# Moving element-wise work between engines, adding scatters and a regrouped up projection in a vision transformer with routed experts

### What does this kernel compute?

```python
x = gelu(bn(conv(x, w0, 1, 1), s0, b0))
# in each of 49 regions of 12x12 pixels:
y = gelu(bn(conv(xr, wdw, 1, 1, groups=G * G * C), sdw, bdw))      # depthwise, nine taps
y = bn(conv(y, wpw, 1, 0, groups=G * G), spw, bpw); xr = y + xr
...
att = softmax(where(causal, q k^T * D ** -0.5, -inf)); h = h + (att v) W_proj + b_proj   # with rotary positions
x = h + proj(softmax(q k^T * scale) v)                             # the second attention, without mask
...
top_vals, top_idx = jax.lax.top_k(xn2 @ w_gate, TOPK)
gates = jax.nn.softmax(top_vals, axis=-1)
def body(acc, p):
    w1, bb1, w2, bb2, g = p
    h = jax.nn.gelu(xn2 @ w1 + bb1, approximate=False)
    return (acc + g[:, None] * (h @ w2 + bb2), None)
```

### Which lines change?

- The stem: the centre tap of the depthwise convolution (a plain multiply that starts the accumulation) moves from VectorE to ScalarE, in three pieces; VectorE keeps the other eight taps.
- Attention: half of the masked keys move from GpSimd to ScalarE (six activations a quarter), the masked values move from VectorE to GpSimd.
- Routing: the gates are worked out within the routing of each part of the tokens and travel in a 194th column of the sorted rows.
- Experts: the up projection runs all products over 128 rows first and then all over 64 rows, with six PSUM banks and a new order of the three pairs (`UPS = (1, 2, 0)`); each tile's result is multiplied by its gate, and scattered with addition into a table of one row per token, which the residual has been written to beforehand.
- The end: the table is copied to the output by four transfers from DRAM to DRAM; the read back and the weighted sum are gone.

```diff
@@ sync queue
             load_rows(0, 0)
+            sp.dma_start(sums[ROWS:].rearrange("(a p) e -> p a e", p=128), filler[:, :, 0:E]).then_inc(sums_set, 16)
+            sp.dma_start(sums[0:ROWS].rearrange("(b t) e -> b t e", t=NTOK), H[:]).then_inc(sums_set, 16)
             load_rows(0, 1)
...
             sp.wait_ge(y_out, 32 * TILES)
-            by_token = results[0:SLOTS].rearrange("(b t j) e -> b t j e", b=NIMG, j=TOPK)
-            for c, (s, m) in enumerate(CMB):
-                sp.dma_start(Y[:, s:s + m], by_token[:, s:s + m]).then_inc(y_back[c], 16)
-            for c, (s, m) in enumerate(CMB):
-                sp.wait_ge(combined, c + 1)
-                sp.dma_start(out[:, s:s + m, :], H[:, s:s + m, :]).then_inc(stored, 16)
+            part = ROWS // OUTS
+            for c in range(OUTS):
+                sp.dma_start(out.rearrange("b t e -> (b t) e")[c * part:(c + 1) * part], sums[c * part:(c + 1) * part]
+                             ).then_inc(stored, 16)
@@ GpSimd, attention and scatter
-                    for h in range(2):
-                        for j in range(4):
-                            last = pool.tensor_tensor(
-                                kbd[sub % 2][:, h, j, :].rearrange("p (g k) -> p g k", g=6),
-                                bc(qkT[u][:, 2 + h, :, 4 * sub + j], 1, 6),
-                                bc(headmask[:], 2, NTOK), ALU.mult)
-                    last.then_inc(kbd_ready, 1)
+                    for j in range(4):
+                        last = pool.tensor_tensor(
+                            kbd[sub % 2][:, 1, j, :].rearrange("p (g k) -> p g k", g=6),
+                            bc(qkT[u][:, 3, :, 4 * sub + j], 1, 6),
+                            bc(headmask[:], 2, NTOK), ALU.mult)
+                    last.then_inc(kbd_ready[1], 1)
+                def values(t, u, sub):
+                    n = 4 * (t + NITS * a) + sub
+                    if sub == 0:
+                        pool.wait_ge(vrep_loaded[u], 32 * (t + NITS * a - u) + 64)
+                    pool.wait_ge(o_out, n + 1)
+                    pool.sem_inc(values_turn, 1)
+                    pool.tensor_tensor(vbd[sub % 2][:], vrep[u][:, 4 * sub:4 * sub + 4, :], bc(vmask[:], 1, 4), ALU.mult
+                                       ).then_inc(v_out, 1)
+                def turn(t, u, final):
+                    for sub in range(4):
+                        values(t, u, sub)
+                        if sub < 2:
+                            keys(t, u, sub + 2)
+                        elif not final:
+                            keys(t + 1, 1 - u, sub - 2)
...
-                    pool.indirect_dma_start(results[:], bass.IndirectOffsetOnAxis(ap=dest[v % 4][:, a:a + 1], axis=0),
-                                            yt[v % 2][:, a, :], None).then_inc(y_out, 16)
+                    pool.indirect_dma_start(sums[:], bass.IndirectOffsetOnAxis(ap=dest[v % 4][:, a, 0:1], axis=0),
+                                            yt[v % 2][:, a, :], None, compute_op=ALU.add).then_inc(y_out, 16)
@@ TensorE, up projection
-                for p in range(3):
-                    pe.wait_ge(gelu_done, 3 * t + p + 2)
+                pe.wait_ge(gelu_done, 3 * t + 3)
+                for p in UPS:
+                    if p == 0 and inside(i, v + 1):
+                        pe.wait_ge(xf_done, t + 3)
                     for c in (2 * p, 2 * p + 1):
-                        pe.matmul(up_bank(v, c), w1s[u][:, 128 * c:128 * c + 128], xf[u][:, 0, :], start=True, stop=False)
+                        pe.matmul(up_bank(c), w1s[u][:, 128 * c:128 * c + 128], xf[u][:, 0, :], start=True, stop=False)
+                for p in UPS:
                     for c in (2 * p, 2 * p + 1):
                         rows = slice(64 * (c % 2), 64 * (c % 2) + 64)
-                        last = pe.matmul(up_bank(v, c), w1s[u][rows, HID + 128 * p:HID + 128 * p + 128], xf[u][rows, 1, :],
+                        last = pe.matmul(up_bank(c), w1s[u][rows, HID + 128 * p:HID + 128 * p + 128], xf[u][rows, 1, :],
                                          start=False, stop=True)
                     last.then_inc(up_mm, 1)
@@ ScalarE, stem (in gelu0) and attention
+                for j in range(3):
+                    y = slice(4 * j, 4 * j + 4)
+                    act.wait_ge(gelu0_done, 3 * n + j + 1)
+                    act.activation(acc[u][:, y], g0[u][:, y], ACT.Identity, scale=wdw[:, k % NGRP, 4:5]
+                                   ).then_inc(center_done, 1)
...
+                def keys(t, u, sub):
...
+                    act.wait_ge(s_mm, n + 1)
+                    for g in range(6):
+                        last = act.activation(kbd[sub % 2][:, 0, :, g * NTOK:(g + 1) * NTOK],
+                                              qkT[u][:, 2, :, 4 * sub:4 * sub + 4].rearrange("p s j -> p j s"),
+                                              ACT.Identity, scale=headmask[:, g:g + 1])
+                    last.then_inc(kbd_ready[0], 1)
...
+                        if sub < 1:
+                            keys(t, u, sub + 3)
+                        elif not final:
+                            keys(t + 1, 1 - u, sub - 1)
@@ VectorE, depthwise
-                dve.wait_ge(gelu0_done, 3 * (n + 1))
-                dve.wait_ge(pw_done, 3 * (n - 1) + 6)
-                for t, (tap, dy, dx) in enumerate(RECTS):
+                dve.wait_ge(center_done, 3 * (n + 1))
+                for t, (dy, dx) in enumerate(TAPS):
...
-                    if t == 0:
-                        ins = dve.tensor_scalar(o, src, w, None, ALU.mult)
-                    else:
-                        dve.wait_ge(dwtap, 8 * n + t)
-                        ins = dve.scalar_tensor_tensor(o, src, w, o, ALU.mult, ALU.add)
+                    if t:
+                        dve.wait_ge(dwtap, 7 * n + t)
+                    ins = dve.scalar_tensor_tensor(o, src, w, o, ALU.mult, ALU.add)
@@ VectorE, attention and experts
-                        if sub < 3:
-                            values(i, u, sub + 1)
-                        elif not final:
-                            values(i + u, 1 - u, 0)
...
+                for a in range(2):
+                    last = dve.tensor_scalar(yt[u][:, a], yt[u][:, a], dest[v % 4].bitcast(F32)[:, a, 1:2], None, ALU.mult)
...
-            for c, (s, m) in enumerate(CMB):
-                dve.wait_ge(y_back[c], 16)
-                for j in range(TOPK):
-                    for t in range(s, s + m):
-                        last = dve.scalar_tensor_tensor(H[:, t, :], Y[:, t, j, :], g12[:, j, t:t + 1], H[:, t, :],
-                                                        ALU.mult, ALU.add)
```

More of the change, by code:

```diff
@@ L78 @@
 DBANK = 6
+UPS = (1, 2, 0)
 PARTS = ((0, 12), (12, 14))
-CMB = [(0, 7), (7, 7), (14, 6), (20, 6)]
+ROWS = NIMG * NTOK
+OUTS = 4
 def bc(ap, dim, n):
@@ L114, in lane @@
     return 64 * (r // RH2) + C1 * (r % RH2)
-RECTS = [(4, 0, 0)] + [(3 * (dy + 1) + dx + 1, dy, dx) for dy in (-1, 0, 1) for dx in (-1, 0, 1) if dy or dx]
+TAPS = [(dy, dx) for dy in (-1, 0, 1) for dx in (-1, 0, 1) if dy or dx]
 ORDER1 = (0, 2, 1, 3)
@@ L229, in vit_tower @@
         X = sb("X", [128, NTOK, E], to=att)
-        XS = sb("XS", [128, NTOK, E + 1], to=att)
+        XS = sb("XS", [128, NTOK, E + 2], to=att)
         N = XS[:, :, 0:E]
@@ L254, in vit_tower @@
         pos = sb("pos", [128, TOPK, NTOK], I32, to=att)
-        id2 = sb("id2", [128, NTOK], I32, to=att)
-        filler = sb("filler", [128, 2, E + 1], to=att)
+        filler = sb("filler", [128, 2, E + 2], to=att)
         full = sb("full", [128, NEXP, MAXT], to=att)
@@ L268, in vit_tower @@
         fill_r = sb("fill_r", [128, NEXP], I32)
-        back = ExitStack()
-        Y = sb("Y", [128, NTOK, TOPK, E], to=back)
-        back.close()
         W1 = sb("W1", [128, NEXP, 3 * HID // 2])
         W2 = sb("W2", [128, NEXP, HC * E])
-        xt = [sb(f"xt{u}", [128, 2, E + 1]) for u in range(2)]
-        dest = [sb(f"dest{v}", [128, 2], I32) for v in range(4)]
+        xt = [sb(f"xt{u}", [128, 2, E + 2]) for u in range(2)]
+        dest = [sb(f"dest{v}", [128, 2, 2], I32) for v in range(4)]
         xf = [sb(f"xf{u}", [128, 2, ET]) for u in range(2)]
@@ L287, in vit_tower, with up_bank @@
         all_values = nc.dram_tensor("all_values", (NIMG, NTOK, E), F32).ap()
-        sorted_x = nc.dram_tensor("sorted_x", (NEXP * ECAP, E + 1), F32).ap()
-        results = nc.dram_tensor("results", (SLOTS + 2 * 128, E), F32).ap()
+        sorted_x = nc.dram_tensor("sorted_x", (NEXP * ECAP, E + 2), F32).ap()
+        sums = nc.dram_tensor("sums", (ROWS + 2 * 128, E), F32).ap()
         ps = ctx.enter_context(nc.psum_tensor("ps", [128, 8, 512], F32))
-        def up_bank(v, c):
-            return ps[:, 2 * ((v + c // 2) % 2) + c % 2, 0:ET]
+        def up_bank(c):
+            return ps[:, c, 0:ET]
         def turned(h):
-            return ps[:, 4, h * ET:(h + 1) * ET]
+            return ps[:, h, ET:2 * ET]
```

(146 more changed lines are left out.)

10 lines of the change are left out of this document (removed).

### What did one profiled run look like?

One profiled execution on the slowest core, in us unless ns is written; L12 is line 12 of the kernel. 1 busy time (PEld: TensorE's weight loads), 2 busy tenths in 40 slices (PEclk: granted clock), 3 DMA queues, 4 the chain that ended last, 5 costly groups with the idle time before them and its releaser, 6 DMA issues.

```text
span 1879.1 us, 33460 instructions
## 1 busy us (share of the span) xinstructions
PE 1445.5 (77%) x11529; PEld 861.8 (46%) x11529; DVE 1460.2 (78%) x1819; ACT 793.3 (42%) x1636; POOL 675.8 (36%) x1031
## 2 busy tenths in 40 slices
PE   3777878777788887776688988588788049999992
PEld 1233333333333333334645557544468037777772
DVE  3999999999999999992589986557765326666675
ACT  0466566556566656653312221333322024444440
POOL 0222322322232232231368782089951722222221
PEclk9878988897897888887899986789966569999996
DMA  3333433443343343331132230153315211111114
GB/s 112 100 97 99 112 95 89 114 104 98 98 110 98 100 112 98 99 71 27 51 71 52 46 55 1 38 100 55 65 18 217 99 56 53 52 52 52 52 45 179
DMA packets 126709, 152.28 MB, mean 81 GB/s; under 512 B 20023, under 2 KB 109473, under 8 KB 126081
## 3 DMA queue, kind: packets, MB, share of 16 engines
q1 hardware_dynamic: 108385, 117.33, 23.1%
q0 software_dynamic: 18208, 33.39, 7.7%
HBM read 86.38 MB, written 20.88 MB: 57 GB/s over the span
## 4 chain that ended last, share of the span: by engine, by line
DVE 39%; PE 33%; POOL 13%; issue 8%; ACT 2%; DMA 2%; SPq 2%; DVEq 0%; POOLq 0%; ACTq 0%
DVE acc L1231 29%; POOL kbd L588 10%; PE ps L921 5%; PE ps L940 4%; PE ps L924 3%; POOL sorted_x L605 3%; DVE acc L1228 3%; PE ps L653 2%; PE ps L798 2%; PE ps L823 2%; PE ps L941 2%; PE ps L708 1%; PE ps L672 1%; PE ps L885 1%; PE ps L886 1%
## 5 line engine op out<-in xcount | busy, mean ns | idle before, releaser
L1231 DVE SCALAR_TENSOR_TENSOR acc<-g,wdw,acc 128x1936 f32<-128x1936 f32 (+1 forms) x320 | 744.6, 2327 | 11.3
L433 POOL DMA_DIRECT2D patches<-g x392 | 219.0, 592 | 644.8 <-ACT g L989 623.4
L588 POOL TENSOR_TENSOR kbd<-qkT,headmask 96x156 f32<-96x156 f32 x512 | 319.8, 660 | 159.1 <-ACTq L1068 91.4
L653 PE MATMUL ps<-xin,w 45*64 45x384 f32 x2880 | 251.9, 502 | 34.7 <-DMA xin<-in_windows_dram 30.6
L672 PE MATMUL ps<-acc,wpw 64*64 64x384 f32 x960 | 147.0, 686 | 169.7 <-ACT acc L974 150.0
L653 PEld LDWEIGHTS ps<-xin,w 45*64 45x64 f32 x2880 | 121.4, 138 | 159.5 <-issue 93.6
L974 ACT ACTIVATE acc<-acc,sbdw 128x768 f32<-128x768 f32 x120 | 103.5, 925 | 194.3 <-DVE acc L1231 184.9
L966 ACT ACTIVATE g<-ps,sb 128x768 f32<-128x768 f32 x120 | 119.0, 992 | 124.0 <-PE ps L653 123.9
L621 POOL DMA_INDIRECT results<-yt,dest x66 | 67.0, 1015 | 262.1 <-DVE yt L1447 244.1
L672 PEld LDWEIGHTS ps<-acc,wpw 64*64 64x64 f32 x960 | 49.2, 187 | 244.4 <-issue 240.4
L989 ACT ACTIVATE g<-ps,bpw 128x192 f32<-128x192 f32 x480 | 155.4, 440 | 12.2 <-PE ps L677 11.0
(11 more groups left out here) (142 smaller groups left out, 2175.6 us busy)
## 6 DMA issues: line engine op xcount, KB each, us to landing
xin<-in_windows_dram SPq DMA_DIRECT2D x160, 236.2 KB
patches<-g SPq DMA_DIRECT2D x392, 54.0 KB
patches<-g POOLq DMA_DIRECT2D x392, 54.0 KB, 2.7
vrep<-all_values SPq DMA_DIRECT2D x64, 312.0 KB
W<-in_W_dram SPq DMA_DIRECT2D x16, 576.0 KB, 11.2
xt<-sorted_x SPq DMA_DIRECT2D x33, 193.0 KB, 2.4
all_values<-XS SPq DMA_DIRECT2D x26, 192.0 KB, 2.0
b2e<-in_L_ffn_b_dram SPq DMA_DIRECT2D x33, 96.0 KB, 2.9
```

What stands on the lines that cost most here:

```text
L433: eng.dma_start(patches[k % 2][:, h, r, :], g3[k % 2][row0:row0 + C1, r // RH2, :, :]).then_inc((q_loaded if h else p_loaded)[k % 2], 16)
L588: last = pool.tensor_tensor(kbd[sub % 2][:, h, j, :].rearrange("p (g k) -> p g k", g=6), bc(qkT[u][:, 2 + h, :, 4 * sub + j], 1, 6), bc(he ...
L653: last = pe.matmul(rowsof(64 * h, 64, 4 * j + 2 * side, 2), w0[rows, dx, :], xin[k % 2][rows, h, 2 * j:2 * j + 2, dx * BI:dx * BI + ROW], ...
L1231: ins = dve.scalar_tensor_tensor(o, src, w, o, ALU.mult, ALU.add)
```

### How fast was the old version?

| what | value |
|---|---|
| time, median of 3 runs | 1878.73 us |
| the profiled execution: its time, its span | 1880.95 us, 1879.1 us |
| busy PE (TensorE matmul) / DVE (VectorE) / ACT (ScalarE) / POOL (GpSimd) | 1445.5 / 1460.2 / 793.3 / 675.8 us |
| chain that ended last, by engine | DVE 39%, PE 33%, POOL 13%, issue 8% |
| the depthwise multiply-adds on that chain (L1231) | 29% |
| masked keys on that chain (L588) | 10% |
| the stem's last depthwise piece on the chain begins | 812.26 us |
| first attention, stretch 980 to 1120 us: masked values on DVE (L1312) | x23, 28.0 us, 1219 ns of one |
| the same stretch: masked keys on POOL (L588), idle before them | x184, 116.9 us, 671 ns of one; 23.5 us idle |
| expert stage, stretch 1560 to 1830 us: L940 / L921 / L941 / L924 on PE | 102.0 / 96.9 / 84.8 / 60.5 us |
| reading the result table back begins on the chain | 1851.76 us |

### What was expected?

Bounds: VectorE until about 850 us, GpSimd in the second attention, TensorE in the experts. Savings of 57 - 12 + 10 + 25 + 23 - 3 - 12 + 10, about 98 us, gave 1782 us, range 1735 to 1835.

### Did it help?

The kernel now needs 6.1% more time.

The kernel became slower: 1992.13 us (median of 4, 1987.53 to 2003.87) against 1877.61 us, a ratio of 1.061 (95% interval 1.055 to 1.066). The profiled execution has a span of 1985.7 us, 106.6 us more than before. First the page of the changed kernel: busy time by engine, granted clock, and the chain that ended last.

A forecast was written before the change was run, and what follows sets the result against it.

The forecast's parts named there:

- four go to the scalar engine: Second attention: four of GpSimd's eight 0.667 us masks a quarter go to ScalarE; with the added multiply, 4.7 us a quarter.
- The stem: Depthwise convolution: giving the 1.42 us multiply to ScalarE saves 57 us over forty steps, 45 us kept for less slack.
- GpSimd in the second attention: Second attention: GpSimd's quarter falls from 5.0 to 4.7 us, its new multiply estimated at 2; 32 quarters save about 10 us.
- VectorE in the first attention: First attention: VectorE loses a multiply, 1.2 us of about 6.1 us, leaving TensorE near its limit; 25 us saved.
- The experts: Expert stage, bound by TensorE: regrouping removes four of six weight-shape changes, 0.7 us a tile, 23 us in 33 tiles.
- The start of the experts: Expert stage: writing the sums ahead of the second row load delays the start by about 12 us.
- added gate arithmetic: Gates and tile arithmetic: claimed to add 3 us.
- The end: End of the kernel: direct copying saves about 10 us.
- The rival: Expert scatters wait on each other, 13 us a tile not 9.5; GpSimd's multiply 3.3 us: about 1900 us; slower, chance 0.07.

### Why was the prediction wrong?

The forecast was 1782 us; the kernel took 1992 us. **The main cause: half of each quarter's key masks went to ScalarE behind the copies of that quarter's outputs, and this closed a loop between ScalarE and TensorE of 8.5 us a quarter on average in the second attention, where a quarter had taken about 5.0 us, and of 9.4 us instead of 6.1 us in the first.** With those masks alone moved ahead of the exponential the changed kernel took 1817.0 us instead of 1992.1; with only those masks added to the kernel before, it went from 1881.2 to 2049.0 us.

The step that failed was "four go to the scalar engine": it took four of the eight masks of a quarter off GpSimd, and the sum then gave them no price and no place. They cost 2.25 us a quarter there (six activations of 0.46 us, overlapping), and ScalarE was busy only 51% over the span, so a sum of busy times would still have passed them. What counts is the place: the masks that TensorE needs at the start of its next round stood behind copies that wait for the last products of this round, so the two engines took turns. Moved ahead, the masks still stand behind a copy that waits for TensorE, but for products from the start of the round, and they are ready in time. The changed kernel's text showed it, since the new call follows the output copies, which wait for the output products of the same quarter.

Of the 180 us lost in the attentions, the traces account for two parts. TensorE waited 136.2 us for masks instead of 53.3 us, 83 us more. And its own busy time in the attentions rose from 401.4 to 495.7 us with the same products, 94 us more, because the granted clock fell, in the second attention to a mean of 0.62, part of the time at 1.2 and part at 2.4 GHz: four products for the next queries and keys took 3.09 us at the low level and 1.64 us at the high one. In the first attention it first fell when TensorE stood still for 4.2 us and soon after for 3.4 us; in the rounds that followed, with waits of at most 2.3 us, it rose and fell again and again. With the masks moved ahead, and nothing else changed, the waits were 13.8 us and the clock 0.86, so the clock followed from the waits.

- **The stem, 45 us forecast for taking the centre tap from VectorE:** close, a little less. The chain shows 43 us in the changed kernel, and 32 and 35 us in the two experiments with the same stem. ScalarE's chain did fit, except around the second convolution, where most of the 18.4 us fall that VectorE waited for the centre tap.
- **GpSimd in the second attention, 10 us forecast (half of its masks away, the value multiply added):** the price of its new multiply was right (2 us estimated, 1.81 us measured), and GpSimd did stop being the bound. With the masks moved ahead, and so the loop gone, this attention with the routing's start took 222.2 us (1189.51 to 1411.69) against 235.5 us before, a gain of 13 us; TensorE set the pace there with 4.29 us a quarter, and not GpSimd with the 4.7 us forecast.
- **VectorE in the first attention, 25 us forecast (the value multiply away):** wrong in itself. With the masks moved ahead that attention still took 271.1 us against 254.6 us. VectorE gave away 32 multiplies of about 1.2 us and was busy 191.9 us all the same, against 195.0 us with the attentions put back. Its two-input operations got longer while GpSimd was multiplying (next section). And the multiply had filled a gap: it stood between the subtraction of the maxima and the sum, while ScalarE works out the exponential. Without it VectorE waited there for ScalarE: 16.9 us in the changed kernel and 22.3 us with the masks moved ahead of the exponential (first line), against 1.1 us with the attentions put back (second line), where this attention took 253.3 us. How much of the 18 us by which it got longer falls to each was not measured. The two attentions together gain nothing even in the better order: 1817.0 us with the masks moved ahead, 1814.7 us with both attentions put back as before and all else changed.

```profile
DVE ssum L1351 <- ACT P L1109: 22.3, 32, 1.3
...
DVE ssum L1312 <- ACT P L1088: 1.1, 2, 0.5
```

- **The experts, 23 us forecast for the regrouped up projection:** close. Once the pipeline runs, a tile takes 8.70 instead of 9.50 us; from the third tile's up projection to the start of GpSimd's last scatter were 301.2 us and are 279.0, 22 us less. No run changed the regrouping alone. The Trainium skill, TensorEngine Tiling (Array Packing), section Key Properties, says that a change of the tiling mode drains TensorE; the trace agrees, with a gap of 0.33 us at each change of weight shape and two changes a tile where there had been six.
- **The start of the experts, -12 us forecast for writing the sums first:** smaller. From the first rows that TensorE turned to the third tile's up projection were 22.2 us and are 29.2, 7 us more; TensorE waited 6.15 us for the second row load behind the sums, where before it had waited 1.21 us, and for ScalarE. The added gate arithmetic did not lengthen the way from the last rank product to the first tile: 85.3 us both times.
- **The end, 10 us forecast for the direct copies:** 15.5 us. From the start of GpSimd's last scatter to the end were 29.7 us and are 14.2 us.
- **The rival, adding scatters at 13 us a tile:** did not happen; a tile takes 8.70 us with them. It forecast slower for a reason that was not there.

Outside the attentions the forecast adds up to 45 + 23 - 3 - 12 + 10 = 63 us, and with both attentions put back the kernel gained 66.5 us. That these are so near is partly luck: the stem gave less than forecast, the start of the experts cost less and the end gave more.

### What carries over to other kernels?

Before moving work to an idle engine, ask what stands ahead of it in that engine's queue, whether any of that waits for the engine which needs the result, and how much other work that engine has between the two: where it has none, the place becomes a loop, however idle the receiving engine is. Ask too what the work left behind: here it had filled a wait of VectorE for ScalarE. Price a loop by adding the pieces once round, with the receiving engine's copies, not by busy shares. And where TensorE idles in every round, count its own pieces longer too; here that was more than half of the loss.

### What was not expected of the hardware?

With the masks moved ahead, a VectorE multiply of two operands in SBUF, 0.48 us at its shortest, took up to 2.13 us in the first attention. The timeline of that kernel (start us, us) shows one beside GpSimd's value multiply:

```profile
1002.56 1.81 POOL L598 TENSOR_TENSOR vbd<-vrep,vmask 104x768 f32<-104x768 f32 x1 [0.84 <-ACT ot L1148]
...
1002.91 1.80 DVE L1355 TENSOR_TENSOR P<-P,srec 128x312 f32<-128x312 f32 x1
```

```profile
L1355 DVE TENSOR_TENSOR P<-P,srec x24: 482/686/2133, 940.9 to 1096.8; 128x312 f32<-128x312 f32 x24
```

VectorE's began 0.35 us after GpSimd's and ended 0.34 us after it. The second fence, that line's instructions in a stretch of the same attention, gives shortest, median and longest in ns. The mean there was 1047 ns, against 510 ns with the attentions put back, where GpSimd ran only the shorter masks beside it, and 483 ns in the changed kernel, where the loop kept the two engines apart. The Trainium skill, SBUF — State Buffer, section Who interferes with whom, says that a VectorE instruction with two inputs in SBUF contends with a GpSimd instruction that reads SBUF, and that issue order decides which of the two blocks; the trace agrees, with 1.80 us for an operation of 0.48 us that began after GpSimd's. That this kept VectorE's busy time where it was in the first attention is read from these rows and from that busy time; no run was made for it alone.
